# Content rows in four planes, loaded in two pieces, with unit 0's transfers reordered

### What does this kernel compute?

```python
k_content = heads(kv_c @ W_kdec, 8)        # kv_c: normalised latents, rank 32
q_content = heads(q_c @ W_qdec, 8)         # q_c: latents, rank 64
q_rope, k_rope = _apply_rope(...), _apply_rope(...)
q = concatenate([q_content, q_rope], -1)   # 40 columns a head
k = concatenate([k_content, k_rope], -1)
attn = softmax(where(causal, q @ k.T * scale, -inf))
x = x + (attn @ v) @ W_o
x = x + moe(_layernorm(x))
```

### What does the change do?

The DRAM tensor `content` has four planes instead of six: the high rows of keys and of queries are stored once, not twice. A load takes two pieces a side: the two planes together, and the high plane again for the repeated rows. In SyncE's order for unit 0, head 1's rotary rows of queries and the content load come ahead of the other heads' rows, of the latents of batch 1 and of the weights of unit 1. The content products of the last 512 columns (`content(3)`) move from ahead of the row maxima into them: the keys' matmul behind chunk 5, the queries' behind chunk 8, their split on ScalarE behind the first row of maxima, on VectorE behind chunks 7 and 9. Unit 1's rounded weights on ScalarE move behind the lead.

```diff
...
 def block_kernel(nc, x, w_qkv, w_kdec, w_vdec, w_qdec, g_kv, w_kr, w_qr, cosT, sinT, w_o, router, gate_up, down,
                  slot_tab, empty, out):
 
-    con = nc.dram_tensor("content", (6, DH * H, B * T), F32, kind="Internal").ap()
+    con = nc.dram_tensor("content", (4, DH * H, B * T), F32, kind="Internal").ap()
     attn = nc.dram_tensor("attn", (P, NT, H * DH), F32, kind="Internal").ap()
     y1_d = nc.dram_tensor("mid", (P, TB, D), F32, kind="Internal").ap()
     xs_d = [nc.dram_tensor(f"slot_x{b}", (TN * P, ROW), F32, kind="Internal").ap() for b in range(B)]
...
 
                 for a in range(2):
                     sp.wait_ge(conl, 2 * i + a + 1)
-                    high_rows = (con[0:3:2], con[3:5])[a][:, :, CH * i:CH * i + CH].rearrange("k p t -> p k t")
-                    sp.dma_start(high_rows, con_h[a][i % 2].rearrange("p (o t) -> p o t", o=1)
-                                 .to_broadcast([P, 2, CH])).then_inc(con_st[a], 16)
-                    sp.dma_start(con[(1, 5)[a], :, CH * i:CH * i + CH], con_l[a][i % 2]).then_inc(con_st[a], 16)
+                    sp.dma_start(con[2 * a, :, CH * i:CH * i + CH], con_h[a][i % 2]).then_inc(con_st[a], 16)
+                    sp.dma_start(con[2 * a + 1, :, CH * i:CH * i + CH], con_l[a][i % 2]).then_inc(con_st[a], 16)
 
             def load_content(v):
 
...
                     sp.wait_ge(con_st[a], 64 * (b + 1))
                     if v < 2:
                         sp.wait_ge(ks_ones, v + 1)
-                    src = con[3 * a:3 * a + 3, :, T * b:T * b + T].rearrange("k (d h) t -> (k d) h t", h=H)
-                    sp.dma_start((ks, qs)[a][p][3 * R:QK, :, :].bitcast(F32),
-                                 src[:, g * HG:g * HG + HG, :]).then_inc(ld_con[p], 16)
+                    src = con[2 * a:2 * a + 2, :, T * b:T * b + T].rearrange("k (d h) t -> (k d) h t", h=H)
+                    stack = (ks, qs)[a][p][3 * R:QK, :, :].bitcast(F32)
+                    both, high = ((0, 2 * DH), (2 * DH, 3 * DH)) if a == 0 else ((DH, 3 * DH), (0, DH))
+                    sp.dma_start(stack[both[0]:both[1]], src[:, g * HG:g * HG + HG, :]).then_inc(ld_con[p], 16)
+                    sp.dma_start(stack[high[0]:high[1]], src[0:DH, g * HG:g * HG + HG, :]).then_inc(ld_con[p], 16)
 
             def load_rotary(v, j, a):
 
...
             store_content(0)
             store_content(1)
             load_rotary(0, 0, 1)
+            load_rotary(0, 1, 1)
+            load_content(0)
+            for j in range(2, HG):
+                load_rotary(0, j, 1)
             load_latents(2)
             load_latents(3)
             sp.wait_ge(wk_full, 8)
             load_rot(1)
-            load_content(0)
-            for j in range(1, HG):
-                load_rotary(0, j, 1)
             for i in (2, 3):
                 store_content(i)
 
...
                         act.wait_ge(ld_stk[(v - 1) % 2][j], 96 * ((v + 1) // 2))
                 act.activation(rot[a][0][:, CH * c:CH * c + CH], t1[:, i % 3, :], ACT.Copy).then_inc(h_ready, 1)
 
-            def content_high(i):
-
-                for a in range(2):
+            def content_high(i, parts=(0, 1)):
+
+                for a in parts:
                     act.wait_ge(cond, 2 * i + a + 1)
-                    if i == 2:
+                    if i >= 2:
 
                         act.wait_ge(con_st[a], 64)
                     act.activation(con_h[a][i % 2].bitcast(F32R), con_bank[a][i][:, :], ACT.Copy).then_inc(conh, 1)
...
                                val_bank[i][:, :].rearrange("p (t h d) -> p t h d", t=KT, h=H),
                                ACT.Copy).then_inc(vsd, 4)
             content_high(2)
-            content_high(3)
-            high_weights(1)
 
             def max_copy(v, m):
 
...
             for m in range((LEAD - 2) // KT):
                 max_copy(0, m)
                 max_row(0, m)
+                if m == 0:
+                    content_high(3)
+            high_weights(1)
 
 
             for b in range(B):
...
                 dve.tensor_tensor(out=kvn[RQ:RQ + RKV, c], in0=bank[4 + i][RQ:RQ + RKV, :],
                                   in1=kvc[RQ:RQ + RKV, c], op=ALU.mult).then_inc(kvnd, 1)
 
-            def content_low(i):
-
-                for a in range(2):
+            def content_low(i, parts=(0, 1)):
+
+                for a in parts:
                     dve.wait_ge(conh, 2 * i + a + 1)
                     dve.tensor_tensor(out=con_l[a][i % 2].bitcast(F32R), in0=con_bank[a][i][:, :],
                                       in1=con_h[a][i % 2], op=ALU.subtract).then_inc(conl, 1)
 
             for q in range(4, 8):
                 rotate(0, q, bank[q % 4])
-            for i in range(4):
+            for i in range(3):
                 content_low(i)
 
             dve.wait_ge(vsd, NT)
...
             for n in range(LEAD):
                 m, k = chunk_of(n)
                 row_max(0, m, k)
+                if n in (7, 9):
+                    content_low(3, ((n - 7) // 2,))
 
             first = mix(0)
 
...
 
             pe.wait_ge(gscaled, 2)
 
-            def content(i):
+            def content_k(i):
 
                 c = slice(CH * i, CH * i + CH)
                 pe.wait_ge(kvnd, i + 1)
                 pe.matmul(con_bank[0][i][:, :], wkd[kv, :], kvn[kv, c], start=True, stop=True).then_inc(cond, 1)
+
+            def content_q(i):
+
+                c = slice(CH * i, CH * i + CH)
                 pe.wait_ge(wk_free, 5 + i)
                 pe.matmul(con_bank[1][i][:, :], wqd[:, :], qcf[:, c], start=True, stop=True).then_inc(cond, 1)
 
-            content(0)
-            content(1)
+            for i in range(2):
+                content_k(i)
+                content_q(i)
             for i in range(4):
 
                 pe.wait_ge(conl, 2 * i + 1 if i < 2 else 2 * (i - 2) + 2)
...
                     mm = pe.matmul(val_bank[i][:, P * t:P * t + P], kvn[kv, CH * i + P * t:CH * i + P * t + P],
                                    wvd[kv, :], start=True, stop=True)
                 mm.then_inc(vpd, 1)
-            content(2)
-            content(3)
+            content_k(2)
+            content_q(2)
 
             def max_chunk(u, m, k):
 
...
                 width = CH if c and half == 0 else max(P * (t + 1), 2 * P)
                 if k == 0 and c == 0:
                     if j == 0:
-                        pe.wait_ge(ld_con[p], 32 * (u // 2 + 1))
+                        pe.wait_ge(ld_con[p], 64 * (u // 2 + 1))
                     pe.wait_ge(ld_stk[p][j], 96 * (u // 2 + 1))
 
                 wait(pe, mx_read, PER_UNIT * u + n + 1 - len(MX))
...
 
                         pe.wait_ge(conl, 5)
                     turn_max(0, n // KT - 1)
+                if n == 5:
+                    content_k(3)
+                if n == 8:
+                    content_q(3)
 
 
             pe.wait_ge(conl, 8)
```

### What does the profiler show before the change?

How to read it: one execution, slowest core, us unless ns; L and a number is a source line. 1 busy time by engine, 2 the same in 40 slices (tenths; PEclk the granted TensorE clock), 3 DMA queues, 4 the chain that set the end, 5 groups by cost and what they waited for, 6 DMA issues and landing times.

```text
span 563.6 us, 10165 instructions
## 1 busy us (share of the span) xinstructions
PE 506.1 (90%) x2770; PEld 309.8 (55%) x2770; DVE 378.8 (67%) x1083; ACT 306.4 (54%) x755; POOL 252.6 (45%) x428
## 2 busy tenths in 40 slices
PE   1999789999999999999889889998889789999990
PEld 1546245544545544645534444553343678999990
DVE  7351577778878878778758767887771566555652
ACT  2723143755845845846834683674376555666650
POOL 7333045336345356346226224617443036776541
PEclk9975575999999999999989999999779999999996
DMA  5059934733834735625733730558116101333113
GB/s 176 19 113 307 300 102 97 186 95 88 197 97 111 181 91 131 149 57 139 162 84 81 178 73 18 122 114 322 44 42 170 40 20 47 107 110 123 49 52 126
DMA packets 43462, 66.52 MB, mean 118 GB/s; under 512 B 14928, under 2 KB 27472, under 8 KB 43184
## 3 DMA queue, kind: packets, MB, share of 16 engines
q1 hardware_dynamic: 40400, 60.59, 41.7%
q0 software_dynamic: 2496, 5.15, 2.7%
q10 hardware_dynamic: 512, 0.13, 0.1%
HBM read 26.10 MB, written 16.99 MB: 76 GB/s over the span
## 4 chain that ended last, share of the span: by engine, by line
PE 69%; DVE 12%; issue 5%; DMA 5%; SPq 4%; ACT 3%; POOL 1%; ACTq 0%; DVEq 0%; POOLq 0%
PE bank L1452 14%; PE bank L1487 12%; PE bank L1473 11%; PE bank L1380 5%; PE bank L1688 5%; DVE m L1059 3%; DVE bank L1064 3%; PE bank L1680 3%; SPq L473 2%; PE bank L1384 2%; PE bank L1667 2%; DMA stack<-content 1%; PE bank L1668 1%; PE bank L1673 1%; PE bank L1496 1%
## 5 line engine op out<-in xcount | busy, mean ns | idle before, releaser
L829 ACT ACTIVATE probs<-bank 128x512 f32<-128x512 f32 (+3 forms) x384 | 172.5, 492 | 138.3 <-PE bank L1473 135.1
L1452 PE MATMUL bank<-stack 120*128 120x512 f32 (+2 forms) x384 | 156.3, 417 | 14.8 <-DVE m L1064 6.0
L1473 PE MATMUL bank<-stack 121*128 121x512 f32 (+2 forms) x384 | 152.7, 427 | 3.2 <-ACT probs L829 2.3
L696 POOL TENSOR_SCALAR_AFFINE_SELECT probs<-probs 128x128 f32<-128x128 f32 x256 | 73.8, 299 | 143.8 <-ACT probs L829 141.6
L1452 PEld LDWEIGHTS bank<-stack 120*128 120x128 f32 x384 | 76.8, 201 | 99.7 <-DVE m L1064 45.1
L1059 DVE TENSOR_REDUCE m<-bank 128x1 f32<-128x512 f32 x128 | 88.2, 689 | 24.5 <-PE bank L1452 23.9
L1473 PEld LDWEIGHTS bank<-stack 121*128 121x128 f32 x384 | 72.9, 197 | 49.8 <-ACT probs L829 32.1
L1064 DVE CUSTOM_DVE_ANT_0 bank<-bank,mask,m 128x128 f32<-128x128 f32 (+3 forms) x128 | 71.1, 556 | 16.8 <-PE bank L1452 7.5
L1487 PE MATMUL bank<-probs,vals 128*9 128x512 f32 (+3 forms) x768 | 81.5, 498 | 0.0
L1064 DVE CUSTOM_DVE_ANT_0 bank<-bank,mask 128x128 f32<-128x128 f32 (+3 forms) x128 | 62.4, 505 | 26.9 <-PE bank L1452 25.6
L1305 DVE TENSOR_TENSOR hid<-bank,sg 128x352 f32<-128x352 f32 x46 | 24.1, 524 | 32.5 <-ACT sg L950 30.6
(11 more groups left out here) (173 smaller groups left out, 712.3 us busy)
## 6 DMA issues: line engine op xcount, KB each, us to landing
stack<-rot_kh SPq DMA_DIRECT2D x64, 128.0 KB, 2.4
stack<-rot_qh SPq DMA_DIRECT2D x64, 128.0 KB, 2.5
stack<-content SPq DMA_DIRECT2D x16, 384.0 KB
stack<-rot_kl SPq DMA_DIRECT2D x32, 128.0 KB, 2.4
content<-probs SPq DMA_DIRECT2D x8, 512.0 KB, 5.4
stack<-rot_ql SPq DMA_DIRECT2D x32, 128.0 KB, 2.6
gu_in<-gate_up SPq DMA_DIRECT2D x8, 352.0 KB, 6.5
slot_x<-empty SPq DMA_DIRECT2D x4, 520.0 KB, 4.5
```

What stands on the lines that cost most here:

```text
L696: pool.affine_select(out=tri_p, in_=tri_p, compare_op=ALU.is_ge, fill=0.0, base=0, pattern=[[1, P]], channel_multiplier=-1).then_inc(maske ...
L829: act.activation(probs[c][:, j, p_off(c, kt):p_off(c, kt) + width], ST[n % len(ST)][:, at:at + width], ACT.Exp, scale=SCALE).then_inc(exp_ ...
L1452: pe.matmul(MX[n % len(MX)][:, 0:width], qs[p][0:QK, j, q0:q0 + P], ks[p][0:QK, j, k0:k0 + width], start=True, stop=True).then_inc(mx_done, 1)
L1473: pe.matmul(ST[n % len(ST)][:, 0:width], ks[p][0:QK + 1, j, P * kt:P * kt + P], qs[p][0:QK + 1, j, q0:q0 + width], start=True, stop=True). ...
```

### How long did it take before?

| | |
|---|---|
| time, median of 3 runs | 566.82 us (564.59 to 568.04) |
| profiled execution: its own time, its span | 565.46 us, 563.6 us |
| mean granted TensorE clock | 0.925 of full speed |
| busy: PE, DVE, ACT, POOL | 506.1, 378.8, 306.4, 252.6 us |
| chain that ended last, by engine | PE 69%, DVE 12%, issue 5%, DMA 5%, SyncE's queue 4% |
| content stores: issues, KB each | 8 of 512 KB (high), 8 of 256 KB (low) |
| content loads: issues, KB each | 16 of 384 KB |
| rotary rows to the stack: issues, KB each | 192 of 128 KB |

### Did it help?

Change in run time: +1.5%.

The changed kernel takes 574.06 us (median of 4 runs, 573.06 to 574.83) against 566.32 us before (4 runs): 1.0146 times as long, interval 1.0109 to 1.0183. The profiled execution took 573.50 us with a span of 571.7 us, 8.1 us more than before.

The account below looks back on a forecast made before the run. It took the start, before unit 0's scores, as bound by a DMA queue backlog: load 3.4 us sooner, less 3.1 us of products paid, 0.3 us won, plus 1 to 1.5 us, giving 565.0 us, range 560.5 to 569.0.

Parts of the forecast that it names:

- The load's pieces: Unit 0's content load: same bytes in twice as many pieces, given no price; it should land near 58.8 us instead of 62.2.
- Smaller stores: Ahead of unit 0's content load: batch 0's four high stores shrink from 512 to 256 KB, worth 2.8 us at 377 GB/s.
- Transfers put behind the load: DMA queue before unit 0's content load: latents and rotary weights behind it, head 1's query rows ahead, 0.6 us net won.
- Products inside the lead: Last 512 columns' products, moved between first row-maxima matmul and first score: of 4.1 us added, 1 us hidden, 3.1 us paid.
- less crowding and a shorter half-clock stretch: Behind unit 0's content load: less crowding, and TensorE's half clock perhaps ending sooner, 1 to 1.5 us won, a guess.

### Why was the prediction wrong?

It forecast 565.0 us (560.5 to 569.0) and put 0.79 on no change; the kernel came out 1.5% slower, at 574.06 us. The main cause is the start: the first score begins 5.4 us later (76.77 us instead of 71.38), for two reasons that experiments separated. The three kernels with only a part of the change whose first score came 2.6 to 4.5 us late were 1.2 to 1.3% slower; the three whose first score was not late showed no loss clear of noise.

- **The load's pieces, the step that failed.** The prediction said that the load reads the same bytes in twice as many pieces, gave that no price and had it land at 58.8 us; it landed at 64.08. Cut into pieces of 16 and 8 partitions, with everything else as before the change, the load took 11.42 us instead of 8.13 and landed 4.3 us later; the kernel was 1.2% slower (interval 0.7 to 1.6%). With the same cut in units 1 to 7 and unit 0's load whole it was not slower (0.9991, 0.9953 to 1.0029). Cut into as many pieces by heads, 24 partitions each, the load took 6.67 us, and the time stayed within 0.7%. While narrow pieces run, the DMA engines are as busy as before and move 71 GB/s instead of 203. The Trainium skill's page "SBUF — State Buffer", section "Door 1: The DMA port swizzle", says that a transfer's rate goes by how many SBUF ports its partitions reach, some 27 GB/s each, with 104 GB/s measured for 16 partitions. An estimate from that page, with the pieces (256 KB into 16 partitions, 128 KB into 8) one behind the other and 4, 2 and 6 ports for 16, 8 and 24 partitions, is 9.6 us for the four of them against 4.8 us for two whole loads of 384 KB. By that rule the trace agrees: 4.3 us later where the estimate has 4.8.
- **Smaller stores: right.** 2.8 us were forecast for storing the high rows once; with narrow pieces in both, the load landed at 63.60 us with them and at 66.50 us without, 2.9 us.
- **Transfers put behind the load: right, and small.** Forecast 0.6 us. With whole loads and the new order the load landed 0.9 us sooner; with the products ahead of the lead as well the time was unchanged (0.9988, 0.9960 to 1.0017). With narrow pieces and single stores the order won nothing: the load landed at 64.08 us with the new order, at 63.60 us with the old.
- **Products inside the lead: right.** 3.1 us were forecast as paid, of the 4.1 us that two matmuls of 2.07 us take; the lead grew from 8.94 to 12.45 us, 3.5. With whole loads the new order cost 1.3% (0.7 to 1.8%) with these products in the lead, and nothing without them. They had stood in a wait of TensorE for the load; taken out of it they only lengthened that wait, to 8.62 us.
- **The sum.** The forecast had 3.4 us won ahead of the load and 3.1 us paid behind it. The terms as measured are 2.9 and 0.9 us won, 4.3 us lost on the pieces and 3.5 us paid in the lead, 4.0 us lost; the trace has 5.4, so 1.4 us are left: the 0.9 us that the order won with whole loads, and the 0.5 us that it lost with narrow pieces. Why it lost them is open. The added 1 to 1.5 us for less crowding and a shorter half-clock stretch showed nowhere: TensorE is at its 1.2 GHz level (granted clock 0.50) from 44 us to the first score in both kernels, and from 76 to 80 us still 0.50 in the changed one, where before it was 0.95.
- **What stays open.** The start is not the whole loss. With the planes and pieces alone and with the order and products alone the kernel took 5.2 and 4.7 us more by the medians, and the first score came only 3.0 and 2.6 us later. In the profiled pair the lag shrinks at first, where the clock of the kernel before fell once more (last section), and then grows: it is 1.7 us at the first normalised sums of unit 0 and 7.4 us at the last of unit 5. VectorE's timeline in the kernel before, then in the changed one:

```profile
142.87 0.29 DVE L1080 TENSOR_TENSOR att<-bank,rec 128x128 f32<-128x128 f32 x1
...
370.10 0.29 DVE L1080 TENSOR_TENSOR att<-bank,rec 128x128 f32<-128x128 f32 x1
```

```profile
144.53 0.29 DVE L1082 TENSOR_TENSOR att<-bank,rec 128x128 f32<-128x128 f32 x1
...
377.53 0.29 DVE L1082 TENSOR_TENSOR att<-bank,rec 128x128 f32<-128x128 f32 x1
```

What makes it grow is not shown. Rows of maxima that land late beside narrow loads are a candidate (one took 11.41 us, and TensorE waits 3.4 us in all for such rows after 76 us), but a row as slow, 10.00 us, in the kernel with narrow pieces in units 1 to 7 alone cost nothing measurable. The clock is another: over the runs the mean granted clock was 0.925 with the order and products alone, 0.939 in the kernel before on the same chip, which a later start may lower by itself.

### What carries over to other kernels?

Bytes don't give a transfer's time: look at how many partitions each piece writes, and price a cut by partitions from a row of a transfer as narrow; a cut along the free axis kept the rate here (198 GB/s against 203). Work that stands in a wait is free where it is: before moving it, make sure that the wait really gets shorter by more than the work costs at its new place. Check at the trace whether what the wait is for lands sooner, as each part of the change is put in alone.

### What did the runs show of the hardware that was not expected?

A transfer can keep the DMA engines as busy and move a third: 71 GB/s at a share of 0.94 while pieces of 16 and 8 partitions were loaded, 203 GB/s at 0.98 with whole loads.

After the first scores TensorE's clock fell to its 1.2 GHz level again in two of the eight profiled executions and not in the others. Windows from 85 to 105 us, of the kernel before and of the changed one (busy us, clock, DMA share, GB/s):

```profile
85.00:105.00 20.00, 19.31 (x59) 11.61 (x59) 14.97 (x33) 10.74 (x26) 9.21 (x16) 0.66 0.50 115
```

```profile
85.00:105.00 20.00, 16.34 (x66) 8.74 (x64) 17.22 (x40) 11.01 (x27) 12.87 (x22) 1.00 0.44 100
```

The granted clock is 0.66 in the one and 1.00 in the other; of the six experiments' profiles only the one with the order and the products moved has 0.66 as well. In the kernel before TensorE had run at 2.4 GHz and been busy for 3.63 of the 5 us from 80 to 85 us, and the clock fell in the next 5 us; in the changed kernel it was busy for 3.30 us from 85 to 90 us, and the clock stayed. From the first score to the first normalised sums of unit 0 it took 71.5 and 71.4 us in the two with the fall and 67.8 to 69.4 us in the others. So a single profile can differ by some 2 to 4 us here for a reason that is probably not the change, since the kernel before has the fall as well. The account above therefore rests on the times of several runs and on the start of the first score, which lies ahead of this stretch.
